# The last step of two layer norms moved to ScalarE, with new orders of steps on four engines

### What does this kernel compute?

```python
h = _layernorm(x, axis=-1) * (1 + ca) + sa          # x: (8, 256, 128) f32; eps 1e-5
q, v, k = split((h @ Wqvk).reshape(8, 256, 3, 16, 8))
weights = softmax((q k^T + causal mask) / sqrt(128))
x = x + ga * ((weights @ v) @ Wo)                   # ga, gb: sign kept, magnitude at least 0.25
h = _layernorm(x, axis=-1) * (1 + cb) + sb
cw = shares of the top 2 of 4 open experts, softmax of h @ gate_w.T
x = x + gb * sum_e cw_e * ((silu(h @ w1_e) * (h @ w3_e)) @ w2_e)   # hidden size 704
# _layernorm(x) = (x - mean) / sqrt(var + eps); sa, ca, ga, sb, cb, gb = silu(c) @ wmod, one row per batch
```

### What was edited?

Normalising becomes one ScalarE activation per tile of 128x128, `x * rstd + off`, with `off = -mean * rstd` made by GpSimd in the step of the root (in the place of veps). The GpSimd and VectorE forms of the step go, and with them the semaphore of batch 0. Causal masking of the scores stays where it was, on VectorE, and that of the exponents on GpSimd. The orders of steps of GpSimd, ScalarE, TensorE and VectorE are planned anew, and so are the banks of TensorE's results; TensorE has 47 warm steps in the place of 52. The code part in full:

```diff
@@ -214,6 +215,7 @@
         mv = sb("mv", [P, 2, NBATCH * TILES, 2])
         veps = sb("veps", [P, 2, NBATCH * TILES])
         rstd = sb("rstd", [P, 2, NBATCH * TILES])
+        off = veps
         minus_half = sb("minus_half", [P, PTILES])
         xn1 = sb("xn1", [P, 2, TILES, D])
         xn2 = sb("xn2", [P, 2, TILES, D])
@@ -335,7 +337,7 @@
         veps_ready = sem("veps_ready")
         var1_ready = sem("var1_ready")
         rstd1_ready = sem("rstd1_ready")
-        xn1_first = sem("xn1_first")
+        root_step = sem("root_step")
         xn1_ready = sem("xn1_ready")
         hT_hi_ready = sem("hT_hi_ready")
         hT_lo_ready = sem("hT_lo_ready")
@@ -451,20 +453,17 @@
             def left(out, value, hi):
                 return nc.gpsimd.tensor_tensor(out, value, hi.bitcast(fp32), ALU.subtract)
 
-            def normalise(xn, k, b, ready):
-                for i in range(TILES):
-                    t = b * TILES + i
-                    ins = nc.gpsimd.tensor_scalar(xn[:, b % 2, i, :], x_sb[:, b * TILES + i, :], mv[:, k, t, 0:1],
-                                                  rstd[:, k, t:t + 1], ALU.subtract, ALU.mult)
-                ins.then_inc(ready, 1)
-
             roots = [0]
 
             def inverse_root(k, t):
                 roots[0] += 1
+                nc.gpsimd.tensor_scalar(mv[:, k, t, 0], mv[:, k, t, 0], -1.0, None, ALU.mult)
                 nc.gpsimd.tensor_scalar(veps[:, k, t], mv[:, k, t, 1], LN_EPS, None, ALU.add).then_inc(veps_ready, 1)
                 pool.wait_ge(veps_ready, roots[0])
-                return nc.gpsimd.tensor_tensor(rstd[:, k, t], veps[:, k, t], minus_half[:, 0:t.stop - t.start], ALU.pow)
+                nc.gpsimd.tensor_tensor(rstd[:, k, t], veps[:, k, t], minus_half[:, 0:t.stop - t.start], ALU.pow
+                                        ).then_inc(root_step, 1)
+                pool.wait_ge(root_step, roots[0])
+                return nc.gpsimd.tensor_tensor(off[:, k, t], mv[:, k, t, 0], rstd[:, k, t], ALU.mult)
 
             def consts_of_setup():
                 nc.gpsimd.memset(ident[:], 0.0).then_inc(ident_step, 1)
@@ -523,11 +522,6 @@
                     pool.wait_ge(var1_ready, b + 1)
                     t = slice(b * PTILES, (b + 1) * PTILES)
                     inverse_root(0, t).then_inc(rstd1_ready, 1)
-                elif kind == "xn1":
-                    pool.wait_ge(rstd1_ready, b // 2 + 1)
-                    if b >= 2:
-                        emptied(pool, "xnT", b - 2)
-                    normalise(xn1, 0, b, xn1_ready)
                 elif kind == "hTlo":
                     pool.wait_ge(hT_hi_ready, b + 1)
                     left(hT_lo[:, b % 2, :], hT[:, b % 2, :], hT_hi[:, b % 2, :]).then_inc(hT_lo_ready, 1)
@@ -541,11 +535,6 @@
                 elif kind == "rs2":
                     pool.wait_ge(var2_ready, b + 1)
                     inverse_root(1, tiles(b)).then_inc(rstd2_ready, 1)
-                elif kind == "xn2":
-                    pool.wait_ge(rstd2_ready, b + 1)
-                    if b >= 2:
-                        emptied(pool, "h2T", b - 2)
-                    normalise(xn2, 1, b, xn2_ready)
                 elif kind == "h2lo":
                     pool.wait_ge(h2_hi_ready, b + 1)
                     left(h2_lo[:, tokens(b)], h2T[:, tokens(b)], h2_hi[:, tokens(b)]).then_inc(h2_lo_ready, 1)
@@ -580,6 +569,13 @@
             def copied(out, in_):
                 return nc.scalar.activation(out, in_, ACT.Copy)
 
+            def normalise(xn, k, b, ready):
+                for i in range(TILES):
+                    t = b * TILES + i
+                    ins = nc.scalar.activation(xn[:, b % 2, i, :], x_sb[:, t, :], ACT.Identity,
+                                               bias=off[:, k, t:t + 1], scale=rstd[:, k, t:t + 1])
+                ins.then_inc(ready, 1)
+
             def modulated(out, in_, b, shift):
                 return nc.scalar.activation(out, in_, ACT.Identity, bias=mod[:, shift, b:b + 1],
                                             scale=mod[:, shift + 1, b:b + 1])
@@ -593,6 +589,16 @@
                     act.wait_ge(attn_w_in, 16)
                     copied(wqk_hi[:], wqvk_sb[:].rearrange("p (n d) -> p n d", d=D)[:, 0:3:2, :]
                            ).then_inc(wqk_hi_ready, 1)
+                elif kind == "xn1":
+                    act.wait_ge(rstd1_ready, b // 2 + 1)
+                    if b >= 2:
+                        filled(act, "xnT", b - 2)
+                    normalise(xn1, 0, b, xn1_ready)
+                elif kind == "xn2":
+                    act.wait_ge(rstd2_ready, b + 1)
+                    if b >= 2:
+                        filled(act, "h2T", b - 2)
+                    normalise(xn2, 1, b, xn2_ready)
                 elif kind == "hT":
                     if b == 0:
                         emptied(act, "md", 0)
@@ -763,10 +769,7 @@
                     last.then_inc(done, 1)
                 elif kind == "xnT":
                     dst, done = free(*step)
-                    if b == 0:
-                        pe.wait_ge(xn1_first, 1)
-                    else:
-                        pe.wait_ge(xn1_ready, b)
+                    pe.wait_ge(xn1_ready, b + 1)
                     transposed(dst, lambda i: xn1[:, b % 2, i, :]).then_inc(done, 1)
                 elif kind == "qk":
                     dst, done = free(*step)
@@ -1028,12 +1031,6 @@
                     if b < 2:
                         dve.wait_ge((x0_in, x_in)[b], 16)
                     moments(0, b * PTILES, PTILES).then_inc(var1_ready, 1)
-                elif kind == "xn1":
-                    dve.wait_ge(rstd1_ready, 1)
-                    for i in range(TILES):
-                        ins = nc.vector.tensor_scalar(xn1[:, 0, i, :], x_sb[:, i, :], mv[:, 0, i, 0:1],
-                                                      rstd[:, 0, i:i + 1], ALU.subtract, ALU.mult)
-                    ins.then_inc(xn1_first, 1)
                 elif kind == "cs":
                     dve.wait_ge(cexp_done, 1)
                     then(nc.vector.tensor_scalar_add(c_tmp[:, 0, :], c_tmp[:, 0, :], 1.0))
```

Of the four orders the beginnings, before (-) and after (+):

```diff
     "POOL":
-        "const.0 const.1 const.2 wqklo.0 rs1.0 const.3 xn1.1 hTlo.0 sel.0 wl.0 hTlo.1 rs1.1 wl.1 xn1.2 xn1.3 rs1.2 "
+        "const.0 const.1 const.2 wqklo.0 rs1.0 const.3 wl.0 hTlo.0 rs1.1 hTlo.1 sel.0 wl.1 wl.2 hTlo.2 rs1.2 rs1.3 "
...
     "ACT":
-        "cexp.0 wqkhi.0 wc.0 wc.1 wc.2 hT.0 wc.3 hThi.0 vev.0 hT.1 hThi.1 qkhi.0 ev.0.0 ev.0.1 qkhi.1 hT.2 wc.4 "
+        "cexp.0 wqkhi.0 wc.0 xn1.0 xn1.1 wc.1 wc.2 hT.0 hT.1 hThi.0 hThi.1 wc.3 vev.0 xn1.2 qkhi.0 xn1.3 hT.2 wc.4 "
...
     "PE":
-        "gw.0@0 cT.0@1 md.0@7 me.0@6 warm.0@0 warm.1@0 warm.2@0 xnT.0@7 warm.3@0 warm.4@0 v.0@0 warm.5@1 warm.6@1 "
-        "xnT.1@7 qk.0@6 warm.7@0 warm.8@0 warm.9@0 warm.10@0 gb.0@2 sp.0@04 warm.11@6 qk.1@7 warm.12@6 sc.0.0@02 "
+        "gw.0@0 cT.0@1 md.0@7 me.0@6 warm.0@0 warm.1@0 warm.2@0 xnT.0@7 xnT.1@5 warm.3@0 v.0@4 warm.4@0 warm.5@0 "
+        "warm.6@0 warm.7@0 warm.8@0 qk.0@0 warm.9@1 warm.10@1 xnT.2@1 gb.0@2 sp.0@46 warm.11@0 qk.1@1 warm.12@0 "
...
     "DVE":
-        "spr.0 st1.0 cs.0 gwe.0 ones.0 cTe.0 xn1.0 mde.0 mee.0 st1.1 gbc.0 gac.0 qklo.0 st1.2 st1.3 fold.0 mx.0.0 "
+        "spr.0 st1.0 cs.0 ones.0 gwe.0 cTe.0 mde.0 mee.0 st1.1 gbc.0 gac.0 st1.2 qklo.0 st1.3 fold.0 qklo.1 mx.0.0 "
...
```

### What does the profiler show before the change?

One profiled execution on the slowest core, in us unless ns is written; L12 is line 12 of the kernel. 1 busy time (PEld: TensorE's weight loads), 2 busy tenths in 40 slices (PEclk: granted clock), 3 DMA queues, 4 the chain that ended last, 5 costly groups with the idle time before them and its releaser, 6 DMA issues.

```text
span 360.9 us, 7184 instructions
## 1 busy us (share of the span) xinstructions
PE 329.1 (91%) x2402; PEld 243.2 (67%) x2402; DVE 271.5 (75%) x908; ACT 223.7 (62%) x375; POOL 255.7 (71%) x251
## 2 busy tenths in 40 slices
PE   2887799978899999899999999899999999999994
PEld 2564566655677776576867676676778777787782
DVE  5989767578497999594997968796947846775672
ACT  2653767758956638559566577675765566555661
POOL 8999759573697748537596767477588489578672
PEclk9989869999999999999999999999999999999999
DMA  8222400000000000000100000000100000100000
GB/s 244 105 83 79 135 30 3 2 3 0 2 0 2 4 0 2 0 3 0 31 3 0 3 1 2 0 3 3 29 2 0 2 1 0 30 2 0 0 2 29
DMA packets 9355, 7.54 MB, mean 21 GB/s; under 512 B 988, under 2 KB 8168, under 8 KB 9320
## 3 DMA queue, kind: packets, MB, share of 16 engines
q1 hardware_dynamic: 9152, 6.69, 6.2%
q10 hardware_dynamic: 168, 0.40, 0.3%
HBM read 6.04 MB, written 1.05 MB: 20 GB/s over the span
## 4 chain that ended last, share of the span: by engine, by line
PE 67%; DVE 19%; POOL 5%; issue 4%; ACT 3%; DMA 1%; POOLq 0%; SPq 0%; ACTq 0%; DVEq 0%
PE ps L707 16%; PE ps L709 14%; PE ps L708 14%; DVE ps L1106 6%; PE ps L852 3%; PE ps L813 3%; POOL hid_lo L452 2%; PE ps L836 2%; DVE work L1165 2%; PE ps L825 2%; PE ps L866 2%; PE ps L719 2%; DVE peak L1106 2%; PE ps L799 2%; PE ps L856 1%
## 5 line engine op out<-in xcount | busy, mean ns | idle before, releaser
L452 POOL TENSOR_TENSOR hid_lo<-work,hid_hi 128x512 fp32r<-128x512 f32 x88 | 112.7, 1292 | 48.3 <-ACT hid_hi L581 48.0
L1106 DVE CUSTOM_DVE_ANT_0 ps<-ps,causal 128x256 f32<-128x256 f32 (+1 forms) x256 | 82.2, 393 | 12.6 <-PE ps L813 12.4
L1154 DVE SCALAR_TENSOR_TENSOR work<-work,ps 128x512 f32<-128x512 f32 x88 | 59.2, 683 | 31.4 <-ACT work L687 31.3
L687 ACT ACTIVATE work<-ps 128x512 f32<-128x512 f32 x88 | 52.4, 595 | 45.4 <-PE ps L709 43.8
L1165 DVE TENSOR_TENSOR work<-work,ps 128x512 f32<-128x512 f32 x88 | 59.5, 684 | 14.5 <-PE ps L709 6.4
L581 ACT ACTIVATE hid_hi<-work 128x512 fp32r<-128x512 f32 x88 | 55.2, 631 | 22.8 <-DVE work L1165 15.5
L642 ACT ACTIVATE probs<-ps 128x768 f32<-128x768 f32 x64 | 48.7, 808 | 15.7 <-PE ps L836 15.5
L538 POOL TENSOR_SCALAR_AFFINE_SELECT probs<-probs 128x1024 f32<-128x1024 f32 x32 | 35.3, 1103 | 15.1 <-ACT probs L642 14.8
L707 PE MATMUL ps<-hid_hi,w_hi 128*128 128x512 f32 x88 | 38.3, 435 | 1.4 <-POOL hid_lo L452 1.3
L707 PE MATMUL ps<-h_hi,w_hi 128*128 128x512 f32 x96 | 39.4, 410 | 0.0
L709 PE MATMUL ps<-h_hi,w_lo 128*128 128x512 f32 x96 | 37.8, 394 | 0.0
(11 more groups left out here) (153 smaller groups left out, 630.0 us busy)
## 6 DMA issues: line engine op xcount, KB each, us to landing
work<-in_L_ffn_w_dram SPq DMA_DIRECT2D x8, 320.0 KB, 3.3
work<-in_L_ffn_w_dram SPq DMA_DIRECT2D x4, 352.0 KB, 4.1
out_dram<-x_sb SPq DMA_DIRECT2D x4, 256.0 KB, 2.3
x_sb<-in_L_attn_h_dram SPq DMA_DIRECT2D x1, 768.0 KB, 6.7
oT<-in_L_wmod_dram ACTq DMA_DIRECT2D x1, 384.0 KB, 4.8
x_sb<-in_L_attn_h_dram SPq DMA_DIRECT2D x1, 256.0 KB, 2.8
work<-in_L_ffn_w_dram SPq DMA_DIRECT2D x8, 32.0 KB, 3.0
wqvk_sb<-in_L_attn_Wqvk_dram SPq DMA_DIRECT2D x1, 192.0 KB, 4.7
```

Of the source, the lines that this page charges most:

```text
L452: return nc.gpsimd.tensor_tensor(out, value, hi.bitcast(fp32), ALU.subtract)
L687: nc.scalar.activation(ring[:, at % RING, :], src, ACT.Tanh, scale=0.5).then_inc(tanh_done, 1)
L1106: ins = nc.vector.tensor_tensor_reduce(out=scores, in0=scores, in1=mask, scale=1.0, scalar=LOWEST, op0=ALU.add, op1=ALU.max, accum_out=top ...
L1154: nc.vector.scalar_tensor_tensor(out=slot, in0=slot, scalar=1.0, in1=banks_of(("g", p, n)), op0=ALU.add, op1=ALU.mult).then_inc(read[place ...
```

### How long did it take before?

| | |
|---|---|
| time, median of 3 runs | 364.16 us (363.38 to 364.33) |
| profiled execution, its own time | 362.64 us |
| its span | 360.9 us |
| mean granted TensorE clock | 0.979 |
| TensorE busy | 329.1 us (91%), 2402 matmuls |
| VectorE busy | 271.5 us (75%) |
| GpSimd busy | 255.7 us (71%) |
| ScalarE busy | 223.7 us (62%) |

### What was predicted before the run?

Waits were taken to bound the kernel before 100 us, with GpSimd full from 20 to 40 us, and TensorE after. The sum 0.3 + 1.5 + 1.5 = 3.3 us off 364.2 gave 360.9 us, between 355.8 and 366.0.

### Did it help?

Run time went up by 2.7%.

| | before | after |
|---|---|---|
| time, median | 364.25 us (363.38 to 365.06, 4 runs) | 373.59 us (372.27 to 377.31, 4 runs) |
| profiled execution, its own time and span | 362.64 us, 360.9 us | 373.78 us, 372.1 us |
| mean granted TensorE clock | 0.979 | 0.955 |

The ratio is 1.0273, with a 95% interval of 1.0196 to 1.035: the change makes the kernel slower by 2.7%.

What follows compares the result with a forecast made beforehand.

Steps and rivals of the forecast that it cites:

- The bound: From about 100 us to the end TensorE bounds the kernel, busy 39.5 of 40 us in the first stretch; only scraps to win.
- GpSimd's relief: 30 normalisations of 0.80 us, some 24 us, leave GpSimd; small root operations and one more hand-over add about 5 us.
- An activation of 0.3 us: On ScalarE, 62% busy, each of 32 activations of half a 128x256 tile takes 0.3 us, about 10 us in all.
- 0.75 us won at each of two pairs: Near 73 and 80 us, normalising pairs of 1.6 us each save 1.0 us, less 0.25 us for the root; together 1.5 us.
- The start wins 0.3 us at most: At the start, TensorE's spread moves by 0.3 us at most, since batch 2's transposes now precede the gate broadcast.
- 1.5 us won from 20 to 60 us: From 20 to 60 us GpSimd loses 4.7 us of normalising, of which perhaps 1.5 us reaches the chain.
- The way to a slower run: In the TensorE-bound part, 14 pairs holding ScalarE's in-order queue lose 0.3 us each, 4.2 us, giving 366 us; slower 0.21.
- The microsecond more at the lower clock: Added to the 4.2 us lost by pairs on ScalarE, a microsecond more at the lower clock, making 366 us.

### Why was the prediction wrong?

Forecast were 360.9 us and a faster kernel; measured were 373.59 us, 2.7% slower and outside of the range of 355.8 to 366.0 us.

**The main cause: the new orders of steps, above all in the first 100 us.** With the new code in the old orders the kernel took 364.86 us (0.9995 of the kernel before, 0.9961 to 1.003); with the old code in the new orders it took 379.04 us (1.0385). With the old order up to about 90 us and the new one behind it, it took 368.73 us (1.0097); with the new order first and the old one behind it, 373.7 us (1.0227). So some 2% are lost in the first 100 us and 0.5 to 1% after. The banks of TensorE's results were planned with the orders, and no run parts the two; the five warm matmuls fewer are part of the new orders too (taking all 52 from the kernel before cost 0.75%). The prediction had read the diff as an operation that moves, and had priced the orders, by far its larger part, at one place only.

**What is lost by 100 us is work that TensorE still has to do.** Before and after:

```profile
100.00:400.00 300.00, 249.62 (x1649) 187.26 (x1647) 197.20 (x566) 160.81 (x277) 180.34 (x161) 0.99 0.02 5
100.00:400.00 300.00, 257.53 (x1692) 192.94 (x1692) 203.35 (x569) 173.29 (x303) 177.62 (x165) 0.99 0.02 5
```

From 100 us to its end TensorE is busy for 7.9 us more in the change, and idle for 3.3 us more (14.6 for 11.3 us). Together these are the 11.2 us between the two spans.

**What the new orders do there.** TensorE's clock has two levels, 1.2 and 2.4 GHz, and the granted clock tells the share. Over the first 100 us of the profiled executions it is 0.93 before and 0.86 after; this is 2 x 7 = 14 us at the lower level before and 2 x 14 = 28 us after. In the change TensorE is busy for only 1.55 us from 62 to 66 us, and then runs at the lower level from 66 to 72 us, though it is busy throughout:

```profile
62.00:66.00 4.00, 1.55 (x22) 0.99 (x26) 3.29 (x22) 3.52 (x7) 0.73 (x1) 0.91 0.00 0
66.00:72.00 6.00, 6.00 (x42) 3.94 (x45) 0.69 (x1) 3.96 (x5) 2.21 (x2) 0.50 0.01 3
```

It stands idle three times in the first of these stretches, in all 2.45 us:

```profile
63.02 0.41 PE L725 MATMUL ps<-ident,xn 128*128 128x128 f32 x2 [0.66 <-ACT xn L575]
64.28 0.51 PE L839 MATMUL ps<-qk_rows 32*128 32x256 f32 x8 [0.85 <-ACT h2T L580]
65.73 0.80 PE L839 MATMUL ps<-qk_rows 32*128 32x256 f32 x8 [0.94 <-issue]
```

In the second, five warm matmuls take 2.50 us and stand ahead of the attention product that has the next place. GpSimd has masked that product's input by 69.24 us, and it begins at 71.52 us. At the full clock the kernel before does four warm matmuls in 1.20 us. After, then before:

```profile
68.14 1.10 POOL L532 TENSOR_SCALAR_AFFINE_SELECT probs<-probs 128x1024 f32<-128x1024 f32 x1 [0.63 <-ACT probs L648]
69.09 2.50 PE L740 MATMUL ps<-spread 128*128 128x512 f32 x5
71.52 0.90 PE L855 MATMUL ps<-probs,v_ones 128*32 128x256 f32 x8
```

```profile
60.64 1.20 PE L734 MATMUL ps<-spread 128*128 128x512 f32 x4
```

With 38 warm matmuls more, eight of them in the last two of the three idle places, the clock from 60 to 100 us went from 0.87 to 0.96 and the kernel took 369.45 us, 4 us less: about half of the loss. TensorE's transposes of batch 1 after the second layer norm, which begin at 81.82 us before and at 85.38 us in the change, then begin at 81.14 us. The other half is lost behind that point and is not traced to one wait. Moving the transposes for which TensorE waited longest made the kernel slower still, 383.12 us: the waits stayed, at other steps, and more clock was lost (21.2 us, for 15.6 us in the change). What in the new orders costs this other half stays open.

**How much the clock weighs.** Over 95 executions of the ten kernels timed here, a microsecond more of lost clock (span times one minus the granted clock) went with 0.59 us more of time within a kernel, at a correlation of 0.80. The change loses 15.6 us of clock, the kernel before 10.2 to 10.6: an estimate by this slope is 3 us of the 9 us. The kernel with 38 warm matmuls more loses 8.8 us of clock, 6.8 us less than the change, which makes 4 us by the slope, as measured. So it won back more than the change had lost by the clock, and only about a third of the loss is the clock's. The Trainium skill ("TensorE: Matmul & The Clock Gate", Terms) gives the penalty as the throttled time times the missing share of the clock, which would be 1 us for each. Here it is 0.59, presumably as TensorE is often not the limit where its clock is low, which no run shows.

**The bound.** That TensorE bounds the kernel from 100 us on held: it is busy for 39.72 of 40 us from 100 to 140 us, 39.53 before. From 100 us to the end it is busy for 94.6% of the time, 95.7% before.

**GpSimd's relief.** Forecast were 24 us off and 5 us on; measured 18.0 us less (255.7 to 237.7). The size was right, but it bought nothing in the old orders (0.9995). In the new orders the new code is 1.1% faster than the old (1.0273 for 1.0385), with intervals that touch; it does not make up for the orders.

**An activation of 0.3 us.** This was mis-sized: it takes 0.482 us, from a plain copy of twice the size at 0.41 us. The two per-partition operands, bias and scale, were overlooked. The Trainium skill ("ScalarE: Activation LUTs", What ACT_TABLE_LOAD costs) puts 186 ns, 0.833 ns for each element of a row and 93 ns for each such operand. The estimate from these figures is 186 + 107 + 186 = 479 ns, and the trace agrees with 482 ns.

**0.75 us won at each of two pairs.** The prediction took 1.0 us for each pair of normalisations that is shorter, less 0.25 us for the longer root. The pair at 80 us went from 1.59 to 0.88 us, the way from the root's first operation to the pair's first from 1.14 to 1.63 us. So 0.2 us stay of 0.75, and the kernel with this code and the old orders shows nothing of it.

**The start wins 0.3 us at most.** It loses 1 us: TensorE's first product of the queries and keys with the spread matrix begins at 21.2 us, 20.2 before. That its transposes stand behind the second root was seen. Not seen was that in ScalarE's new list the normalising of batch 2 is also ahead of the high part of batch 0's queries and keys. ScalarE idles 2.21 us for the root, and that copy begins at 18.91 us, 16.88 before (ScalarE's timeline, after and before):

```profile
18.13 0.88 ACT L575 ACTIVATE xn<-x_sb,veps,rstd 128x128 f32<-128x128 f32 x2 [2.21 <-POOL veps L466]
18.91 0.57 ACT L570 ACTIVATE qk_hi<-ps 128x512 fp32r<-128x512 f32 x1
```

```profile
16.88 0.60 ACT L581 ACTIVATE qk_hi<-ps 128x512 fp32r<-128x512 f32 x1 [0.32 <-PE ps L709]
```

**1.5 us won from 20 to 60 us.** GpSimd has 4.2 us less to do there, as forecast (4.7), but what of it would reach the chain of waits was a guess, and no run bears it out. TensorE's clock in that stretch is 0.79, for 0.83 before.

**The way to a slower run.** The prediction named 366 us, by pairs that hold ScalarE's queue in the TensorE-bound part. Such pairs in ScalarE's queue with the old orders cost nothing (0.9995), so the move to that queue is not it. The microsecond more at the lower clock that it added was the part that came true, and it was larger (by the profiled executions 14 us more at the lower level in the first 100 us).

The step that failed is the sum itself: 3.3 us won by the operation, with the new orders taken as being as good as the old. In the old orders the operation is worth 0 (0.9995), and the rest of the change, the orders, costs 2.7%: what they take is priced nowhere in the sum.

### What carries over to other kernels?

When a diff moves an operation and also reorders every engine's steps, the new orders are a change of their own; two runs, new code with old orders and old code with new orders, part them. Joining two orders at one point of the program, crosswise, then tells roughly which stretch loses the time. To see where a kernel falls behind, compare the start of one step that all variants have, with the same work ahead of it; busy time does not show it. A long wait in an in-order queue is no proof of a badly placed step: look first at what will wait in its stead.

### What did the runs show of the hardware?

Normalising a 128x128 tile with two per-partition operands takes 0.48 us on ScalarE (scale and bias) and 0.80 us on GpSimd (subtract and multiply). On GpSimd a power over 128x2 takes 0.72 us and over 128x4 1.05 us, and an operation on 128x2 some 0.2 us.

The same program does not get the same clock in every execution: the kernel before ran from 360.94 us at a clock of 0.986 to 368.47 us at 0.962. With four executions the interval of a ratio was 0.5 to 0.8% to either side, with eleven 0.4%, so a difference of 1% between orders of steps wants about ten. Two kernels with the same order up to 97 us had 705 and 663 matmuls done by 100 us, at a clock of 0.86 and 0.83.

In the change the clock stands at 0.50 from 66 to 72 us. No idle place just before is longer than 0.94 us, but from 62 to 66 us TensorE was busy for only 1.55 us. The lower clock then makes the filling matmuls themselves long (five in 2.50 us, for four in 1.20 us).
